# Eight blocks on eight cores: the layer norms of six linear-attention layers normalise the turned residual

## The chip, the cores and the metric

The kernel runs on all eight cores of one Trainium2 chip. Each core takes one of eight sequences of 256 tokens and 128 features, with all the weights, and talks to no other core. The metric is the device time of the slowest core, in microseconds (us); lower is better. TensorE multiplies matrices, VectorE and ScalarE work element by element, GpSimd does the rest, SyncE issues the loads and the two stores.

## The reference, cut to what matters

Eight blocks in a row, each with a residual. The change touches only the seventh, `_L1_attn_b_ref`: six layers of linear attention and an MLP.

```python
def _L1_attn_b_ref(x, ln1_w, ln1_b, wq, wk, wv, wo, bo, ln2_w, ln2_b, w1, w2):
    # DIM = 128, DEPTH = 6, HEADS = 8, FF_MULT = 4, LN_EPS = 1e-05
    for i in range(DEPTH):
        xn = _layernorm(x, ln1_w[i], ln1_b[i])
        q, k, v = heads(xn @ wq[i]), heads(xn @ wk[i]), heads(xn @ wv[i])
        q = softmax(q, axis=-1)          # over the 16 features of a head
        k = softmax(k, axis=-2)          # over the 256 tokens
        context = einsum('bhnd,bhne->bhde', k, v)
        attn = einsum('bhnd,bhde->bhne', q, context)
        x = merge(attn) @ wo[i] + bo[i] + x
        xn = _layernorm(x, ln2_w[i], ln2_b[i])
        hdn = xn @ w1[i]
        hdn = where(hdn >= 0, hdn, 0.01 * hdn)
        x = hdn @ w2[i] + x
    return x
```

The blocks before it are causal attention, a ternary MLP, linear attention, the MLP again, a block of Taylor-feature and sliding-window attention, and a mixture of experts; the mixture follows once more behind it. All data is float32.

## The kernel before

Every engine has its own list of instructions, written out by hand, and waits on semaphores. The phases follow one another in every list as A, F, B, f, C, D, E, d; `E` is the six layers, `e_layer(l)` on each engine. The 256 tokens are two tiles of 128 (`T = 2`), t = 0 and 1. TensorE writes into eight PSUM banks, which `claim` hands out in turn: a claim waits until the product that was there before has been read. `mm(o, lhsT, rhs)` is a product in float32, which the trace shows as two records; a `transpose` is a product with the identity and one record.

**The residual.** `z` holds x less its mean over the features, 128 columns, and in column 129 the mean. `center_outputs(l)` on VectorE makes the output weights `wo`, `w2` and the bias `bo` mean-free and puts the means into an extra column, so that z stays mean-free and a layer norm needs only the mean square. GpSimd adds the output bias to z (`z<-z,w_e`, semaphore `e_zb`) at some time between the first norm and the y products.

**A norm before the change** (tile t): VectorE adds the product to z; `sum_and_stats` takes the sum of squares with the epsilon (`zz`, `var_eps`); GpSimd raises it to the power -1/2 (`rstd`, one column); VectorE multiplies z by it (`tiled_apply`, `xn`, L929); TensorE turns it, since the next product wants features on the partitions (`ln_transpose`, L346); ScalarE for tile 0 (L1421) and VectorE for tile 1 (L956) copy it out of PSUM into `xnT`, multiplied by the norm's weight and with its bias added. There are two norms in each layer: the first ahead of q, k and v, the second ahead of the MLP. The stretch between two layers, with the first norm of the next one, is called the boundary here; layer 0's first norm takes its own way (`twin_apply`), which makes z too.

**Behind the first norm**: the key product turned (`e_kT`), the q and v products; VectorE takes the keys' maximum (`e_km`), ScalarE the exponential (`e_kTe`), TensorE turns it back (`e_k`), then context (`e_c`), key sums (`ones`), context times `wo` (`e_m`), the turned queries (`e_qT`) and the y products, which VectorE adds to z. **Behind the second norm**: eight up products (4 chunks of 128 hidden features by 2 tiles), ScalarE's leaky slope (`e_h`, in the region `probs`), eight down products, added to z.

**Dummies.** `keep_busy(o, n)` multiplies the identity by itself n times. Seven stand in each `ln_transpose`, ahead of the turn of tile 0, and two ahead of the y products. Nothing reads them.

## Time and profile before

| | |
|---|---|
| median of 3 runs | 210.3 us (209.66 to 211.38) |
| the profiled execution | 211.39 us, span of its slowest core (3) 209.7 us |
| spans of the other cores | 206.1 to 209.0 us |
| granted TensorE clock, mean of a core | 0.975 to 1.000; core 3: 0.988 |
| busy share on core 3 | TensorE 89%, VectorE 65%, ScalarE 43%, GpSimd 27% |
| instructions | 3814, of which TensorE 1365 products |

The span goes from the first to the last instruction of a core; the device time is longer by what lies around it. Shares are means over the whole span. The six layers lie between about 111 and 196 us.

### The profile page before, as it was taken

To read this page: it belongs to the slowest core of one execution; us is meant where nothing else is said; L and a number is where in the kernel's file an instruction comes from. 1 tells how busy PE (TensorE), PEld (TensorE's weight loads), DVE (VectorE), ACT (ScalarE), POOL (GpSimd) and SP (SyncE) were. 2 spreads that over 40 slices of the span, in tenths; PEclk is the share of its full clock that TensorE was granted. 3 is DMA by queue.
4 is the path that set the end of the run, shared out by engine and by line. 5 is a ranking of instruction groups with operands and counts; after the bars stand their busy time and mean duration, and the time that the engine had idled before them with its cause. 6 is when DMAs were issued, how large, how long until landed. Compare 5 with 4: busy or idle time off the path is not lost.

```text
span 209.7 us, 3814 instructions; the slowest of 8 cores (206.1 to 209.7 us)
## 1 busy us (share of the span) xinstructions
PE 186.5 (89%) x1365; PEld 158.8 (76%) x1365; DVE 136.1 (65%) x472; ACT 91.1 (43%) x232; POOL 56.0 (27%) x101
## 2 busy tenths in 40 slices
PE   6787999899789999999986897998989988989994
PEld 5676967798658668778975796887878867968892
DVE  2348659985852897854786576656666665763485
ACT  2351416722523599965663123223322331242671
POOL 4407522503521584200204221230231032212120
PEclk9999999999988999999999999999999999999998
DMA  4999993000000000000000000000000000000000
GB/s 94 330 291 331 341 330 111 2 3 2 0 3 0 0 0 3 2 3 0 3 0 0 0 3 0 2 0 5 0 0 3 0 0 2 3 0 0 3 0 25
DMA packets 1858, 9.93 MB, mean 47 GB/s; under 512 B 224, under 2 KB 880, under 8 KB 1456
## 3 DMA queue, kind: packets, MB, share of 16 engines
q1 hardware_dynamic: 1840, 9.69, 14.7%
q8 instruction: 11, 0.18, 0.4%
q14 instruction: 7, 0.06, 0.1%
HBM read 9.56 MB, written 0.13 MB: 46 GB/s over the span
## 4 chain that ended last, share of the span: by engine, by line
PE 54%; DVE 22%; issue 9%; ACT 7%; POOL 5%; DMA 2%; SPq 0%; DVEq 0%; POOLq 0%
PE ps L333 46%; POOL rstd L1726 3%; DVE turns L889 3%; PE ps L346 2%; DVE d_comb L1286 2%; DMA x<-in_x 2%; DVE z L889 2%; DVE xn L941 1%; ACT e_kTe L1623 1%; ACT xnT L1421 1%; DVE e_km L1338 1%; DVE b_kmax L1088 1%; DVE values L889 1%; PE ps L621 1%; DVE b_qsum L1107 1%
## 5 line engine op out<-in xcount | busy, mean ns | idle before, releaser
L333 PE MATMUL ps<-ident 128*128 128x128 f32 x328 | 45.8, 290 | 2.2 <-POOL ident L1668 1.6
L333 PEld LDWEIGHTS ps<-ident 128*128 128x128 f32 x328 | 42.8, 205 | 4.0 <-POOL ident L1668 1.6
L1726 POOL TENSOR_TENSOR rstd<-var_eps,neg_half 128x1 f32<-128x1 f32 (+1 forms) x26 | 14.7, 573 | 81.5 <-DVE var_eps L914 60.1
L1421 ACT ACTIVATE xnT<-ps,w_c 128x128 f32<-128x128 f32 x12 | 5.5, 458 | 33.1 <-PE ps L346 33.1
L333 PE MATMUL ps<-xnT,w_e 128*128 128x128 f32 x120 | 17.2, 288 | 1.4 <-ACT xnT L1421 1.1
L333 PEld LDWEIGHTS ps<-xnT,w_e 128*128 128x128 f32 x120 | 14.8, 190 | 3.8 <-issue 3.4
L346 PE MATMUL ps<-ident,xn 128*128 128x128 f32 x34 | 10.2, 312 | 7.0 <-DVE xn L941 4.2
L889 DVE TENSOR_TENSOR z<-ps,z 128x129 f32<-128x129 f32 x24 | 6.5, 290 | 12.5 <-PE ps L333 12.5
L346 PEld LDWEIGHTS ps<-ident,xn 128*128 128x128 f32 x34 | 4.7, 143 | 11.9 <-issue 5.7
L333 PE MATMUL ps<-w_e,probs 128*128 128x129 f32 x96 | 11.7, 275 | 0.0
L1643 ACT ACTIVATE probs<-ps 128x256 f32<-128x256 f32 x24 | 8.6, 383 | 7.1 <-PE ps L333 6.7
L333 PEld LDWEIGHTS ps<-w_e,probs 128*128 128x128 f32 x96 | 11.2, 192 | 0.0
L929 DVE TENSOR_SCALAR xn<-z,rstd 128x128 f32<-128x128 f32 x22 | 6.3, 287 | 6.0 <-POOL rstd L1726 5.4
L1419 ACT ACTIVATE xnT<-ps 128x128 f32<-128x128 f32 x5 | 1.4, 278 | 17.9 <-PE ps L346 17.9
L1445 ACT ACT_TABLE_LOAD x7 | 9.0, 1283 | 0.1
L956 DVE TENSOR_SCALAR xnT<-ps,w_c 128x128 f32<-128x128 f32 x12 | 4.9, 410 | 5.8 <-PE ps L346 5.8
L333 PE MATMUL ps<-w_d,values 128*128 128x128 f32 x64 | 8.1, 275 | 0.0
L333 PEld LDWEIGHTS ps<-w_d,values 128*128 128x128 f32 x64 | 7.9, 192 | 0.2
L1768 POOL TENSOR_TENSOR c_km<-c_kc,quarter 128x1024 fp32r<-128x1024 f32 x3 | 5.6, 1891 | 6.6 <-DVE c_kc L1169 6.6
L1726 POOL TENSOR_TENSOR root<-var_eps,pos_half 128x4 f32<-128x4 f32 x2 | 2.2, 1097 | 17.6 <-DVE var_eps L908 17.6
L889 DVE TENSOR_TENSOR probs<-ps,c_max 128x384 f32<-128x384 f32 (+1 forms) x12 | 6.8, 592 | 0.0
L1668 POOL TENSOR_SCALAR_AFFINE_SELECT turns<-turns 128x512 f32<-128x512 f32 x8 | 4.9, 639 | 6.6 <-ACT turns L1521 6.6
(268 smaller groups left out, 442.0 us busy)
## 6 DMA issues: line engine op xcount, KB each, us to landing
w_e<-in_w_e SPq DMA_DIRECT2D x1, 2505.0 KB, 28.0
w_b<-in_w_b SPq DMA_DIRECT2D x1, 2112.0 KB, 12.1
w_e<-in_w_e SPq DMA_DIRECT2D x1, 1670.0 KB, 21.1
w_e<-in_w_e SPq DMA_DIRECT2D x1, 835.0 KB, 15.8
w_d<-in_w_d SPq DMA_DIRECT2D x1, 776.0 KB, 14.0
w_f<-in_w_f SPq DMA_DIRECT2D x1, 512.0 KB, 5.2
w_c<-in_w_c SPq DMA_DIRECT2D x1, 396.5 KB, 11.8
w_a<-in_w_a SPq DMA_DIRECT2D x1, 192.0 KB, 3.5
```

What stands on the lines that cost most here:

```text
L333: return pe.matmul(o, lhsT, rhs, start=start, stop=stop, skip_group_check=True)
L346: pe.transpose(o[:, 0:P], xn[:, t, :], ident[:, :]).then_inc(S("ln_T"), 1)
L889: return dve.tensor_tensor(o, a, b, op)
L929: dve.tensor_scalar(xn[:, t, :], z[:, t, 0:P], rstd[:, t:t + 1], None, ALU.mult).then_inc(S("ln_xn"), 1)
L956: last = dve.tensor_scalar(xnT[:, tile_cols(t)], o, w_col, b_col, ALU.mult, ALU.add)
L1286: return dve.tensor_reduce(d_comb[:, t, :], d_he[:, t, :].rearrange("p (e f) -> p f e", e=NE), X, ALU.add)
L1421: last = act.activation(xnT[:, 0:P], o, ACT.Identity, bias=b_col, scale=w_col)
L1445: act.activation(table_use[:, :], neg_half[:, 0, 0:1], function)
L1643: act.activation(e_h[:, c, :], bank(("e_u", l, c))[:, 0:SEQ], ACT.Prelu, alpha=LEAKY)\
L1668: return pool.affine_select(out=o, in_=o, pattern=pattern, compare_op=op, fill=fill, base=base, channel_multiplier=mult)
L1726: return pool.tensor_tensor(o, a, half, ALU.pow)
L1768: pool.tensor_tensor(c_km[:, 4 * i:4 * i + 4, :], c_kc[:, i - 1, :].unsqueeze(1).to_broadcast([P, 4, SEQ]), quarter[:, :].unsqueeze(2).to_ ...
```

## The change

**The norm** (all but layer 0's first). TensorE turns z itself, without waiting for the power, and ScalarE copies the turned z out of PSUM with the norm's weight as the scale (`e_zw`, in the region `turns`). When GpSimd has the power (`e_rs`, one column per tile), TensorE multiplies: the column is read as a 128x128 matrix whose columns are all the same, times the identity, which writes the reciprocal deviation of token n into column n of every partition (`spread`; banks `e_R` at the boundary, `e_N` in the second norm). VectorE multiplies the two (`e_normalise`) into `xnT`.

**The second norm's turned z** is not turned after the addition. It is put together in PSUM, in two banks set aside for it (`zT`, banks 6 and 7; the ring of the others is 6 in this phase): a product of z with the identity, before attention is done (`residual`), and later a product of `e_m` with `e_qT`, added on top. Since z then must hold the output bias already, TensorE waits for `e_zb` ahead of `residual(0)`.

**Biases.** The first norm's bias is left out of the keys (constant over the tokens, it drops out of their softmax). Queries and values read a second copy of `xnT` with the bias added (`with_bias`, `e_xT`). The second norm's bias goes through `w1` as four products with one column (`e_bias`), which ScalarE copies into `e_cols` and uses as the bias of the slope activation.

**Dummies.** 2 ahead of the first spread and 1 ahead of the y products, 1 ahead of the second norm's spread; the 7 stay in layer 0's first norm and in the phases outside E. The semaphores of E's products become one, `e_product`. The up products take the order (0,0), (1,0), (2,0), (0,1), (1,1), (2,1), (3,0), (3,1) of chunk and tile.

TensorE, from the end of layer 0's down products to layer 1's key product, before: the dummies, the turns of the scaled tiles, the key products.

```order
L333 MATMUL ps<-ident 128x128 [waits ln_xT0]
L333 MATMUL ps<-ident 128x128 x6
L346 MATMUL ps<-ident,xn 128x128 [waits ln_xn]
L346 MATMUL ps<-ident,xn 128x128 [waits ln_xn,ln_xT1]
L333 MATMUL ps<-xnT,w_e 128x128 [waits ln_xT0,e_h,e_in1]
L333 MATMUL ps<-xnT,w_e 128x128 [waits ln_xT1]
```

And after:

```order
L836 MATMUL ps<-ident,z 128x128 [waits z_sum,e_h] x2
L350 MATMUL ps<-ident 128x128 [waits e_h]
L350 MATMUL ps<-ident 128x128
L350 MATMUL ps<-ident,e_rs 128x128 [waits e_rs]
L350 MATMUL ps<-ident,e_rs 128x128 [waits e_rs,e_h]
L350 MATMUL ps<-xnT,w_e 128x128 [waits e_xT,z_sum,e_in1]
L350 MATMUL ps<-xnT,w_e 128x128 [waits e_xT]
```

The turns wait for the addition alone (`z_sum`) and have moved ahead of the dummies; two products wait for the power.

TensorE, layer 1, from the dummies ahead of the y products to the first up products, before:

```order
L333 MATMUL ps<-ident 128x128 [waits e_k0,e_v]
L333 MATMUL ps<-ident 128x128
L333 MATMUL ps<-e_m,e_qT 128x129 [waits e_qT0,e_m]
L333 MATMUL ps<-e_m,e_qT 128x129 [waits e_qT1]
L333 MATMUL ps<-ident 128x128 [waits e_k1]
L333 MATMUL ps<-ident 128x128 x6
L346 MATMUL ps<-ident,xn 128x128 [waits ln_xn]
L346 MATMUL ps<-ident,xn 128x128 [waits ln_xn,e_ctx]
L333 MATMUL ps<-xnT,w_e 128x128 [waits e_qT1,e_qT0,ln_xT0,e_m,e_krec]
L333 MATMUL ps<-xnT,w_e 128x128
```

And after, where `w_c` holds the norm's bias and `e_qT,e_m` is the product that completes the turned z:

```order
L350 MATMUL ps<-ident 128x128 [waits e_ctx,e_k1]
L350 MATMUL ps<-e_m,e_qT 128x129 [waits e_qT0,e_m]
L350 MATMUL ps<-e_m,e_qT 128x129 [waits e_qT1]
L350 MATMUL ps<-e_qT,e_m 128x128 x2
L350 MATMUL ps<-w_c,w_e 128x1 [waits e_krec]
L350 MATMUL ps<-w_c,w_e 128x1 x3
L350 MATMUL ps<-ident 128x128 [waits e_m]
L350 MATMUL ps<-ident,e_rs 128x128 [waits e_rs]
L350 MATMUL ps<-ident,e_rs 128x128 [waits e_rs,e_qT0]
L350 MATMUL ps<-xnT,w_e 128x128 [waits e_bias,z_sum,e_xT,e_qT1]
L350 MATMUL ps<-xnT,w_e 128x128 [waits e_xT] x7
```

Between the y products and the first product that waits for the power there were seven dummies; now two completing products, four bias products and one dummy stand there.

VectorE at the same boundary, before:

```order
L889 TENSOR_TENSOR z<-ps,z 128x129 [waits e_d_mm]
L914 ISA zz,var_eps<-z 128x128 [waits z_sum]
L914 ISA var_eps 128x1
L929 TENSOR_SCALAR xn<-z,rstd 128x128 [waits ln_rs] x2
L956 TENSOR_SCALAR xnT<-ps,w_c 128x128 [waits ln_T]
L1338 TENSOR_REDUCE e_km<-ps 128x1 [waits e_kT_mm]
```

And after, where `turns` is `e_zw` as the input and the copy with the bias, `e_xT`, as the output:

```order
L947 TENSOR_TENSOR z<-ps,z 128x129 [waits e_product]
L971 ISA zz,e_var<-z 128x128 [waits z_sum]
L971 ISA e_var 128x1
L947 TENSOR_TENSOR xnT<-ps,turns 128x128 [waits e_product,e_zw]
L1382 TENSOR_SCALAR turns<-xnT,w_c 128x128 [waits e_xT]
L947 TENSOR_TENSOR xnT<-ps,turns 128x128 [waits e_product,e_zw]
L1382 TENSOR_SCALAR turns<-xnT,w_c 128x128 [waits e_xT]
L1401 TENSOR_REDUCE e_km<-ps 128x1 [waits e_product]
```

Two scalings and one copy have become two multiplications from PSUM, and a bias copy stands behind each of them; GpSimd's addition of the bias to z waits for `e_product` (the second turn) in place of `ln_xn`.

The diff, cut to its core (the semaphores' new names are left out where nothing else changes):

```diff
 TensorE, e_layer(l):
-                ln_transpose(u)
+                b2 = cols[:, 3 * DEPTH + l:3 * DEPTH + l + 1]
+                ring["banks"] = ALL_BANKS[:-T]
+                def spread(t, name, which, busy=0):
+                    o = claim(pe, (name, l, t), "e_xT", e_norm(l, which) + t + 1)
+                    keep_busy(o, busy)
+                    pe.wait_ge(S("e_rs"), e_norm(l, which) + t + 1)
+                    done(mm(o[:, 0:P], e_rs[:, t:t + 1].to_broadcast([P, P]), ident[:, :]))
+                if l == 0:
+                    ln_transpose(LN_OF["E"])
+                else:
+                    for t in range(T):
+                        o = claim(pe, ("e_T", l, t), "e_zw", e_norm(l, 0) + t + 1)
+                        pe.wait_ge(S("z_sum"), 2 * T * l - T + t + 1)
+                        done(pe.transpose(o[:, 0:P], z[:, t, 0:P], ident[:, :]))
+                    spread(0, "e_R", 0, 2)
+                    spread(1, "e_R", 0)
...
-                    mm(o[:, 0:P], xnT[:, tile_cols(t)], wq).then_inc(S("e_q_mm"), 1)
+                    pe.wait_ge(S("e_xTb"), T * l + t + 1)
+                    done(mm(o[:, 0:P], e_xT[:, tile_cols(t)], wq))
...
+                zT = [claim(pe, ("e_z", l, t), "e_zw", e_norm(l, 1) + t + 1, (ALL_BANKS[t - T],)) for t in range(T)]
+                def residual(t):
+                    mm(zT[t][:, 0:P], z[:, t, 0:P], ident[:, :], True, False)
+                pe.wait_ge(S("e_zb"), l + 1)
+                residual(0)
                 for t in range(T):
                     o = claim(pe, ("e_k", l, t), f"e_k{t}", l + 1)
                     pe.wait_ge(S("e_kexp"), l + 1)
...
+                residual(1)
...
-                keep_busy(sums[0], 2)
+                keep_busy(sums[0], 1)
...
-                ln_transpose(u + 1)
+                for t in range(T):
+                    done(mm(zT[t][:, 0:P], e_m[:, 0:P], e_qT[:, tile_cols(t)], False, True))
+                o = claim(pe, ("e_bias", l), "e_bias", l + 1)
+                for c in range(NF):
+                    last = mm(o[:, c:c + 1], w1[:, tile_cols(c)], b2)
+                done(last)
+                spread(0, "e_N", 1, 1)
+                spread(1, "e_N", 1)
...
 VectorE:
-                    dve.tensor_scalar(xn[:, t, :], z[:, t, 0:P], rstd[:, t:t + 1], None, ALU.mult).then_inc(S("ln_xn"), 1)
+            def e_normalise(l, which, t):
+                name = ("R", "N")[which]
+                dve.wait_ge(S("e_zw"), e_norm(l, which) + t + 1)
+                dve.wait_ge(S("e_product"), e_product(l, f"{name}{t}"))
+                tt(xnT[:, tile_cols(t)], bank((f"e_{name}", l, t))[:, 0:P], e_zw[:, tile_cols(t)], ALU.mult)\
+                    .then_inc(S("e_xT"), 1)
...
+                def with_bias(t):
+                    dve.tensor_scalar(e_xT[:, tile_cols(t)], xnT[:, tile_cols(t)], b_col, None, ALU.add)\
+                        .then_inc(S("e_xTb"), 1)
                 if l == 0:
...
-                else:
-                    tiled_apply(u)
-                ln_turned(u, col(0), col(1))
-                if l == 0:
+                    ln_turned(u, cols[:, 0:1])
+                    with_bias(0)
+                    with_bias(1)
                     twin_inner(u)
+                else:
+                    e_normalise(l, 0, 0)
+                    with_bias(0)
+                    e_normalise(l, 0, 1)
+                    with_bias(1)
...
 ScalarE:
+                def turned(name, which):
+                    for t in range(T):
+                        act.wait_ge(S("e_product"), e_product(l, f"{name}{t}"))
+                        act.activation(e_zw[:, tile_cols(t)], bank((f"e_{name}", l, t))[:, 0:P], ACT.Copy,
+                                       scale=col(2 * which)).then_inc(S("e_zw"), 1)
...
-                ln_out(u + 1, col(2), col(3))
+                turned("z", 1)
+                act.wait_ge(S("e_product"), e_product(l, "bias"))
+                act.activation(e_cols[:, l % 2, :], bank(("e_bias", l))[:, 0:NF], ACT.Copy).then_inc(S("e_bias"), 1)
+                act.wait_ge(S("e_bias"), l + 1)
                 for c in range(NF):
-                    act.activation(e_h[:, c, :], bank(("e_u", l, c))[:, 0:SEQ], ACT.Prelu, alpha=LEAKY)\
+                    act.activation(e_h[:, c, :], bank(("e_u", l, c))[:, 0:SEQ], ACT.Prelu,
+                                   bias=e_cols[:, l % 2, c:c + 1], alpha=LEAKY)\
...
 GpSimd:
-                pool.wait_ge(S(f"e_in{E_LOAD_OF[l]}"), 16)
-                pool.wait_ge(S("ln_xn"), xn_count(u + 1))
+                    pool.wait_ge(S("e_product"), e_product(l, "T1"))
                 pool.wait_ge(S("e_out"), l + 1)
```

## Rows read from the trace of the kernel before

**Rows 1.** The page: chain that ended last; groups of instructions (busy, mean ns).
```profile
PE 54%; DVE 22%; issue 9%; ACT 7%; POOL 5%; DMA 2%; SPq 0%; DVEq 0%; POOLq 0%
...
L1421 ACT ACTIVATE xnT<-ps,w_c 128x128 f32<-128x128 f32 x12 | 5.5, 458 | 33.1 <-PE ps L346 33.1
...
L889 DVE TENSOR_TENSOR z<-ps,z 128x129 f32<-128x129 f32 x24 | 6.5, 290 | 12.5 <-PE ps L333 12.5
```

**Rows 2.** Timeline, boundary of layers 0 and 1: start, length (us), engine, instruction, count.
```profile
123.72 0.29 DVE L889 TENSOR_TENSOR z<-ps,z 128x129 f32<-128x129 f32 x1 [0.98 <-PE ps L333]
123.97 1.73 PE L333 MATMUL ps<-ident 128*128 128x128 f32 x14
...
124.43 1.09 POOL L1726 TENSOR_TENSOR rstd<-var_eps,neg_half 128x1 f32<-128x1 f32 x2 [4.96 <-DVE var_eps L914]
...
125.55 0.29 DVE L929 TENSOR_SCALAR xn<-z,rstd 128x128 f32<-128x128 f32 x1 [0.25 <-POOL rstd L1726]
...
125.97 0.69 POOL L1800 TENSOR_TENSOR z<-z,w_e 128x258 f32<-128x258 f32 x1 [0.46 <-issue]
...
126.33 0.41 DVE L956 TENSOR_SCALAR xnT<-ps,w_c 128x128 f32<-128x128 f32 x1 [0.49 <-PE ps L346]
...
127.32 0.42 DVE L1338 TENSOR_REDUCE e_km<-ps 128x1 f32<-128x256 f32 x1 [0.58 <-PE ps L333]
...
138.08 0.29 DVE L889 TENSOR_TENSOR z<-ps,z 128x129 f32<-128x129 f32 x1 [0.97 <-PE ps L333]
```

**Rows 3.** Timeline, second norm and MLP of layer 0.
```profile
116.49 0.37 ACT L1636 ACTIVATE e_m<-ps,e_krec 128x129 f32<-128x129 f32 x1 [1.66 <-PE ps L333]
...
116.59 0.67 PE L333 MATMUL ps<-ident 128*128 128x128 f32 x4
116.60 0.29 DVE L1372 COPY e_qT<-ps 128x128 f32<-128x128 f32 x1 [0.29 <-PE ps L834]
...
117.10 0.62 PE L333 MATMUL ps<-e_m,e_qT 128*128 128x129 f32 x4
...
117.60 0.49 DVE L889 TENSOR_TENSOR z<-ps,z 128x129 f32<-128x129 f32 x2 [0.71 <-PE ps L333]
...
118.38 1.09 POOL L1726 TENSOR_TENSOR rstd<-var_eps,neg_half 128x1 f32<-128x1 f32 x2 [4.70 <-DVE var_eps L914]
...
120.28 2.06 PE L333 MATMUL ps<-xnT,w_e 128*128 128x128 f32 x16
...
121.26 1.50 ACT L1643 ACTIVATE probs<-ps 128x256 f32<-128x256 f32 x4 [1.12 <-PE ps L333]
...
122.18 1.95 PE L333 MATMUL ps<-w_e,probs 128*128 128x129 f32 x16
```

**Rows 4.** Timeline, keys and attention of layers 0 and 1.
```profile
115.30 0.50 PE L333 MATMUL ps<-ones,probs 128*128 128x1 f32 x4
...
127.78 0.47 ACT L1623 ACTIVATE e_kTe<-ps,e_km 128x256 f32<-128x256 f32 x1 [1.48 <-DVE e_km L1338]
...
129.16 0.68 PE L333 MATMUL ps<-probs 128*128 128x128 f32 x4 [0.34 <-ACT probs L1633]
```

**Rows 5.** VectorE's L941 (durations in ns); timeline, start of the kernel.
```profile
L941 DVE TENSOR_SCALAR xn<-x,mv,rstd x4: 343/620/1089, 6.1 to 27.7; 128x128 f32<-128x128 f32 x4
...
5.98 0.95 POOL L1688 MEMSET b_ctx<- 128x1024 f32 x1
6.06 1.16 DVE L941 TENSOR_SCALAR xn<-x,mv,rstd 128x128 f32<-128x128 f32 x2 [0.83 <-POOL rstd L1726]
```

**Rows 6.** Timeline, layer 0: GpSimd's z addition and the key turns.
```profile
113.00 0.69 POOL L1800 TENSOR_TENSOR z<-z,w_e 128x258 f32<-128x258 f32 x1 [1.46 <-DVE z L941]
...
114.02 0.43 PE L818 MATMUL ps<-ident,e_kTe 128*128 128x128 f32 x2 [0.22 <-ACT e_kTe L1623]
```

**Rows 7.** Busy time by stretch: PE, PEld, DVE, ACT, POOL, granted clock, DMA.
```profile
60.00:66.00 6.00, 5.95 (x24) 3.92 (x24) 2.41 (x13) 1.39 (x4) 1.82 (x3) 0.72 0.00 0
```

**Rows 8.** The page: granted TensorE clock, tenths, in 40 slices of the span.
```profile
PEclk9999999999988999999999999999999999999998
```

More of the change, by code:

```diff
@@ L72, in x_sum_before, with e_product, e_norm @@
     return T * (PHASES.index(key) - 1) + tile + 1
-TILED = range(LN_OF["E"] + 1, LN_OF["E"] + 2 * DEPTH)
 def var_count(u):
-    return sum(T if v in TILED else 1 for v in range(u + 1))
+    return u + 1
 def rstd_count(u):
-    return sum(T if v in TILED else 1 for v in range(u + 1) if v not in (LN_OF[key] for key in "FfCE"))
+    return sum(v not in (LN_OF[key] for key in "FfCE") for v in range(u + 1))
 def xn_count(u):
     return T * (u - (u > LN_OF["D"]))
+E_PRODUCTS = {name: i + 1 for i, name in enumerate((
+    "T0", "T1", "R0", "R1", "kT", "q0", "q1", "v", "k0", "k1", "c", "ks", "m", "qT0", "qT1", "y0", "y1", "z0", "z1",
+    "bias", "N0", "N1", "u0", "u1", "u2", "u3", "d0", "d1"))}
+def e_product(l, name):
+    return len(E_PRODUCTS) * l + E_PRODUCTS[name] - E_PRODUCTS["R1"]
+def e_norm(l, which):
+    return T * (2 * l + which - 1)
 def hybrid_program(nc, w, out):
@@ L251, in hybrid_program @@
         e_krec = sb("e_krec", [P, 1])
+        e_cols = sb("e_cols", [P, 2, NF])
+        e_var = sb("e_var", [P, T])
+        e_rs = sb("e_rs", [P, T])
+        take = carve(turns)
+        e_zw, e_xT = take(SEQ), take(SEQ)
         e_ctx = sb("e_ctx", [P, P])
@@ L858, in e_layer @@
                     if c == NF - 1:
-                        last.then_inc(S("e_d_mm"), 1)
+                        done(last)
             phase_a()
@@ L869, in _ @@
                 e_layer(l)
+            ring["banks"] = ALL_BANKS
             moe(1, "d")
@@ L955, in ln_turned @@
                 else:
-                    last = dve.tensor_scalar(xnT[:, tile_cols(t)], o, w_col, b_col, ALU.mult, ALU.add)
+                    last = dve.tensor_scalar(xnT[:, tile_cols(t)], o, w_col, None, ALU.mult)
                 last.then_inc(S(f"ln_xT{t}"), 1)
@@ L1420, in ln_out @@
                 else:
-                    last = act.activation(xnT[:, 0:P], o, ACT.Identity, bias=b_col, scale=w_col)
+                    last = act.activation(xnT[:, 0:P], o, ACT.Copy, scale=w_col)
                 last.then_inc(S("ln_xT0"), 1)
```

148 lines of the change are left out of this document (74 added, 74 removed).

## The prediction, made before the change was run

> **What bounds the kernel now.** I read the page first. The chain that ended last gives TensorE 54%, VectorE 22%, ScalarE 7% and GpSimd 5% [rows 1]: a relay between engines, in which TensorE is the longest runner. DMA has 2% of it, so loads can be left out. Then I read the timeline of the six layers. They repeat every 14.36 us (the addition of the down product begins at 123.72 and at 138.08, and so on to the last layer), so one layer gives them all; I use the boundary between layers 0 and 1 [rows 2] and the second norm of layer 0 [rows 3]. In both the reader is to follow one token tile from the addition of the residual to the turned, normalised tile `xnT`. At the boundary tile 1 decides: power ends at 124.43+1.09 = 125.52, scaling `xn` runs 125.55 to 125.84, the turn on TensorE follows, then VectorE's `xnT` 126.33 to 126.74, and `e_km` starts at 127.32, 0.58 after that. In the second norm tile 0 decides: TensorE runs 16 records of the up product from 120.28 and 16 of the down product from 122.18 without a gap, so whatever brings the first up product forward brings the layer's end forward.
>
> **Prices.** Two records make one f32 product. The 16 records from 120.28 to 122.18 give 0.119 us each, so a product occupies the queue for 0.24. A product's start to its consumer's start is 0.50 (117.10 to 117.60) [rows 3]. VectorE's addition from PSUM with an SBUF operand takes 0.29 [rows 1]; the new multiplication has that form. A VectorE instruction starts about 0.03 after what it waits for (125.52 to 125.55), and two that do not wait stand 0.2 apart (two of 0.29 took 0.49 together).
>
> **Boundary norm (five times).** Removed from tile 1's path: `xn`, the turn, and a 0.41 copy: 1.22 us from 125.52 to 126.74. In its place: the spreading product, up to 0.06 to be released, 0.50 to its consumer, and 0.29 for the multiplication: 0.85, which would put `xnT` at 126.37, a gain of 0.37. The turn of z and its scaling copy on ScalarE lie beside the power: the additions end at 124.01 and, with one sum of squares between them, about 0.55 later, so the turns end about 124.9 and both copies, at about 0.37 each (the e_m copy, same form, takes that [rows 3]), by 125.35, before the first spread is out. Two things eat at the 0.37. First, `with_bias(0)` stands between the two multiplications in VectorE's queue. Two dummies follow the second turn (about 124.74 to 125.21), so the first spread starts 125.21 though the power was ready at 124.97; multiplication 0 runs 125.71 to 126.00, the bias addition starts 126.03, and multiplication 1 cannot start before 126.24: it ends 126.53, and 0.21 is left. Second, GpSimd. Its addition of the output bias to z (0.69 long) waited for `xn` of tile 1 and started at 125.97 [rows 2]; it now waits only for the turns and so follows the power, from about 125.55 to 126.25, right where the bias addition wants to run. The trace has that meeting: at 6.06 us a VectorE tensor-scalar from SBUF to SBUF began while a GpSimd memset ran from 5.98 for 0.95, and one such instruction took 1089 ns against 343 for the shortest of its kind [rows 5]: it finished 0.22 after the memset. With 0.22 after 126.25 the bias copy ends about 126.47, and the multiplication queued behind it about 126.5 to 126.75. I take 126.6, between the two: gain 0.14. Bounds: 0.37 if neither obstacle holds, -0.1 if the stall adds 0.3 to the 126.53.
>
> The Trainium skill (SBUF — State Buffer, section Who interferes with whom) states that a VectorE tensor-scalar in a two-port mode and a GpSimd instruction exclude each other for the whole instruction, while a VectorE instruction with one SBUF input outside these modes is free. The 1089 ns agree; by that rule the multiplications from PSUM pass unhindered and only the bias copy is held. Without the rule the term would be 0.21 instead of 0.14, so the sum 0.35 us better.
>
> **The first half's other additions** are filler that I cost at nothing, and here is the cover. The query and value products now read the second copy; its first half is there by about 126.5 and its second by 126.95, while TensorE reaches them at about 126.85 and 127.1. The residual product of tile 0 (0.24) is queued ahead of the turns of the exponentiated keys: the q and v products, eight records, occupy 0.95 behind the key products, and the turns must wait for the 0.47 us exponential that started at 127.78 [rows 4] anyway, so TensorE has some 0.3 free. Residual 1 falls in the 0.34 that TensorE waits for the key copy before the context product [rows 4]. If either cover fails, 0.1 to 0.24 per layer is lost.
>
> **Second norm (six times).** First, one dummy instead of two ahead of the y products: these wait now for two dummies until 117.10, though `e_qT` of tile 0 ends at 116.89; they can start at about 117.01, 0.09 earlier. From there TensorE's queue holds y (4 records), residual-completing products (4), slope bias (8), a dummy (2), then the spread: 18 x 0.118 = 2.12, so the first spread starts 119.13, although its power (118.38+0.53, less 0.09) is ready at 118.82. The one-column products are no cheaper: four such records took 0.50 [rows 4]. Multiplication 0 then runs 119.63 to 119.92, and the up product starts 0.14 later, 120.06, against 120.28: gain 0.22. Tile 1 is ready by 120.25, and the new order asks for it only after three products (0.72). Bounds: 0.1 if a one-column record costs 0.135 each, 0.45 if it costs half (then 0.24 of the queue's 0.31 excess goes with it). ScalarE's first slope activation comes one product later (it began 0.98 after the up products, at 121.26) and is perhaps 0.09 longer (a pointer operand: the `xnT` activation with two took 0.458 [rows 1], the copy above with one 0.37); it ends 1.7 after the start of the up products, and the down product asks for it at 1.9: covered by 0.2.
>
> **Layer 0 (once)** keeps the old norm. Both bias copies (0.21 apart) now stand on VectorE ahead of the two instructions that write z, so z is written about 0.3 later; GpSimd's z addition, 113.00 [rows 6], starts about 113.3 and ends 114.0, and the first residual product waits for it ahead of the key turns, which start at about 114.35 instead of 114.02. Loss 0.3; bounds 0.1 and 0.5.
>
> **Sum.** 5 x 0.14 + 6 x 0.22 - 0.3 = 1.7; one layer in six shows its y products 0.13 later behind the dummies than the rest, which adds 0.1: 1.8 us. The profiled execution took 211.39 (span 209.7 and 1.7 around it) and goes to 209.6. The median of the three runs is 210.3, 1.1 below it; the same saving gives **208.5 us**, 0.9% less. The unknown sizes reach from 5 x (-0.1) + 6 x 0.1 - 0.5 = -0.4 (210.7) to 5 x 0.37 + 6 x 0.45 - 0.1 = 4.45 (205.8). About 1% is what a measurement of this kernel can tell from no change.
>
> **Rivals.**
> *The short path pays in full* (17%). The bias copy does not hold the second multiplication, and the one-column products run at half price. For: in the second norm the power is ready 0.3 before TensorE gets to the spread, so every record saved there pays. Against: [rows 4, 5]. 205.8 to 207; I name 206.3.
> *The norms are only re-arranged* (20%): the held copy and the queued bias products consume what the shorter path gives; it does not do what it says. 5 x 0 + 6 x 0.1 - 0.5 = 0.1: 210.2. For it speaks that each of these shifts is a few tenths against stalls of the same size.
> *The clock falls in the layers* (10%), the one on the slow side. Now 7 dummies stand ahead of each turn; the change leaves 2 or 1, and in the 2.6 us from 123.97 the full-width records fall from 18 to 14. Before, the granted clock dips only in two of the page's 40 slices, ahead of the layers [rows 8]; the stretch 60 to 66 us shows 0.72, a spell at the 1.2 GHz level instead of 2.4 which loses 6 x 0.28 = 1.7 us if TensorE bounds it [rows 7]. It came after stretches in which TensorE waited between small products. One spell cancels the gain (210.2), two give 211.9, and from the third on the kernel is slower by over 1%: 208.5 + 3 x 1.7 = 213.6, which is the time I name for this case. Against: the sparsest stretch of a layer, from the key turns to the y products, has about 14 full-width records in 3.4 us and never brought a fall; the new boundary is no sparser, and the residual products fill that very stretch.
>
> **How the numbers follow.** Forecast 208.5, 53%, its own range 207.4 to 209.6. Under a gain of 1% lies 208.2: 16 of the 17 and 24 of the 53 are faster. The range 206.2 to 210.9 leaves out the clock's case and the far end of the first rival. Faster by over 1%: 0.40; within 1%: 0.51; slower by over 1%: 0.09.
>
> **What would show it.** At a boundary: `e_km` about 0.14 closer to the additions' start (3.60 now), GpSimd's z addition directly behind the power, and the bias copy longer than 0.29 beside it, which would confirm the stall. In the second norm: first spread on TensorE directly behind the dummy and not behind the power; z addition to the up product 2.55 instead of 2.68. A layer period of 14.0 instead of 14.36. Layer 0: key turns at +0.3. I am wrong if the period stays, if a granted clock below 1 shows up after 111 us, or if the up and down products no longer run without a gap.

## The result, and the profile after

The changed kernel took 209.39 us in the median of 13 runs, the kernel before 211.29 in the median of 13: ratio 0.993, 95% interval [0.9906, 0.9955]. The ratio compares the runs as a whole; the two medians alone would give 0.991. The profiled execution took 209.39 against 211.39, with a span of 207.7 us on its slowest core. By the ratio that is 0.7% less where 0.9% was forecast (208.5 from the 210.3 of the three runs known then), and inside the range. A few executions of some kernels ran 5 to 10% longer, with a lower granted clock on the cores of one die, and are left out of every figure here.

The page of the changed kernel: granted clock in 40 slices, then groups of instructions (busy, mean ns). Its line of shares by engine adds up to 46% only, so the shares aren't compared with [rows 1]; the page's groups are.

```profile
PEclk9999799999999999999999999999999999999999
...
L1717 ACT ACTIVATE probs<-ps,e_cols 128x256 f32<-128x256 f32 x24 | 9.4, 475 | 12.7 <-PE ps L350 12.7
L947 DVE TENSOR_TENSOR xnT<-ps,turns 128x128 f32<-128x128 f32 x22 | 6.4, 290 | 12.6 <-PE ps L350 12.6
L947 DVE TENSOR_TENSOR z<-ps,z 128x129 f32<-128x129 f32 x24 | 6.4, 290 | 12.5 <-PE ps L350 12.5
```

The residual addition from PSUM still takes 290 ns, the new multiplication of the same form takes 290 too, and ScalarE's slope activation with a bias 475, where the one without took 383 on the page before (four within 1.50 in [rows 3]). On this core the clock dips once before the layers; in the layers it is full on all eight cores.

The timeline of the boundary of layers 0 and 1 in the changed kernel (start, length, engine, instruction, count, idle time before it), against [rows 2]:

```profile
123.56 0.29 DVE L947 TENSOR_TENSOR z<-ps,z 128x129 f32<-128x129 f32 x1 [0.98 <-PE ps L350]
...
124.26 1.09 POOL L1801 TENSOR_TENSOR e_rs<-e_var,neg_half 128x1 f32<-128x1 f32 x2 [4.75 <-DVE e_var L971]
...
125.12 0.84 PE L350 MATMUL ps<-ident,e_rs 128*128 128x128 f32 x4
125.32 0.69 POOL L1876 TENSOR_TENSOR z<-z,w_e 128x258 f32<-128x258 f32 x1
...
125.61 0.29 DVE L947 TENSOR_TENSOR xnT<-ps,turns 128x128 f32<-128x128 f32 x1 [0.89 <-PE ps L350]
125.94 0.29 DVE L1382 TENSOR_SCALAR turns<-xnT,w_c 128x128 f32<-128x128 f32 x1
...
127.00 0.42 DVE L1401 TENSOR_REDUCE e_km<-ps 128x1 f32<-128x256 f32 x1 [0.26 <-PE ps L350]
...
137.57 0.29 DVE L947 TENSOR_TENSOR z<-ps,z 128x129 f32<-128x129 f32 x1 [1.00 <-PE ps L350]
```

The layer's period is 137.57 - 123.56 = 14.01 us; it was 14.36. From the addition to `e_km` there are 3.44 us, before 3.60. GpSimd's z addition (125.32) now follows the power, and VectorE's bias copy (125.94) starts just before it ends and takes its usual 0.29: the longer record that the prediction named as the sign of the stall did not come.

The second norm and the MLP of layer 0 in the changed kernel, against [rows 3]:

```profile
116.64 0.29 DVE L1435 COPY e_qT<-ps 128x128 f32<-128x128 f32 x1 [0.29 <-PE ps L887]
...
117.08 0.68 PE L350 MATMUL ps<-e_m,e_qT 128*128 128x129 f32 x4
...
117.65 0.49 DVE L947 TENSOR_TENSOR z<-ps,z 128x129 f32<-128x129 f32 x2 [0.71 <-PE ps L350]
...
118.05 0.95 PE L350 MATMUL ps<-w_c,w_e 128*128 128x1 f32 x8
...
118.42 1.09 POOL L1801 TENSOR_TENSOR e_rs<-e_var,neg_half 128x1 f32<-128x1 f32 x2 [4.78 <-DVE e_var L971]
...
119.16 0.95 PE L350 MATMUL ps<-ident,e_rs 128*128 128x128 f32 x4
...
119.66 0.29 DVE L947 TENSOR_TENSOR xnT<-ps,turns 128x128 f32<-128x128 f32 x1 [1.10 <-PE ps L350]
...
120.09 2.02 PE L350 MATMUL ps<-xnT,w_e 128*128 128x128 f32 x16
...
121.95 2.01 PE L350 MATMUL ps<-w_e,probs 128*128 128x129 f32 x16
```

The eight one-column records (118.05) stand between the y products and the spread; the spread starts at 119.16 behind the dummy, while the power of tile 0 is ready near 118.97. From the z addition to the up products there are 2.44 us, before 2.68.

Layer 0's keys in the changed kernel, against [rows 6], and layer 1's, against [rows 4]:

```profile
112.74 0.42 DVE L1401 TENSOR_REDUCE e_km<-ps 128x1 f32<-128x256 f32 x1
112.96 0.69 POOL L1876 TENSOR_TENSOR z<-z,w_e 128x258 f32<-128x258 f32 x1 [1.80 <-issue]
...
113.79 0.46 PE L350 MATMUL ps<-ident,z 128*128 128x128 f32 x2 [0.40 <-POOL z L1876]
...
114.09 0.38 PE L866 MATMUL ps<-ident,e_kTe 128*128 128x128 f32 x2
```

```profile
127.46 0.47 ACT L1694 ACTIVATE e_kTe<-ps,e_km 128x256 f32<-128x256 f32 x1 [2.22 <-DVE e_km L1401]
...
127.70 0.39 PE L350 MATMUL ps<-ident,z 128*128 128x128 f32 x2
...
128.08 0.42 PE L866 MATMUL ps<-ident,e_kTe 128*128 128x128 f32 x2
```

The keys' maximum in layer 0 of the kernel before:

```profile
112.94 0.43 DVE L1338 TENSOR_REDUCE e_km<-ps 128x1 f32<-128x256 f32 x1
```

In layer 0 the residual product (113.79) waits 0.40 for GpSimd's z addition and the key turns stand behind it. The keys' maximum is late too: it starts 1.85 after the turns of the first norm (112.74 against 110.89), before the change 1.69 (112.94 against 111.25). In layer 1 the turns (128.08) follow the exponential (127.46 + 0.47) as they did before: 0.15 behind its end, both residual products in the shade.

Split by four points of the chain, the period reads (layer 1, us):

| stretch | before | after | gain | forecast |
|---|---|---|---|---|
| down product's addition to `e_km` | 3.60 | 3.44 | 0.16 | 0.14 |
| `e_km` to the y products' addition | 4.66 | 4.67 | -0.01 | 0.09 |
| that addition to the first up product | 2.67 | 2.44 | 0.23 | 0.13 |
| first up product to the down product's addition | 3.43 | 3.46 | -0.03 | 0 |
| period | 14.36 | 14.01 | 0.35 | 0.36 |

### The profile page after: what moved, and what is told of

It reads as the page before. It is cut to its first block and busy times, and to the rows that moved or that the text cites. A ratio compares the mean times of both kernels' runs of the same rounds, so it can differ in the third digit from the quotient of the medians.

```text
span 207.7 us, 3875 instructions; the slowest of 8 cores (203.9 to 207.7 us)
## 1 busy us (share of the span) xinstructions
PE 188.5 (91%) x1359; PEld 160.0 (77%) x1359; DVE 134.6 (65%) x473; ACT 95.4 (46%) x249; POOL 55.7 (27%) x101
## 5 line engine op out<-in xcount | busy, mean ns | idle before, releaser
L350 PE MATMUL ps<-ident 128*128 128x128 f32 x194 | 30.5, 297 | 2.3 <-POOL ident L1743 1.6
L350 PEld LDWEIGHTS ps<-ident 128*128 128x128 f32 x194 | 26.9, 208 | 3.7 <-POOL ident L1743 1.6
L1801 POOL TENSOR_TENSOR e_rs<-e_var,neg_half 128x1 f32<-128x1 f32 x22 | 11.9, 550 | 60.8 <-DVE e_var L971 60.8
L1717 ACT ACTIVATE probs<-ps,e_cols 128x256 f32<-128x256 f32 x24 | 9.4, 475 | 12.7 <-PE ps L350 12.7
L947 DVE TENSOR_TENSOR xnT<-ps,turns 128x128 f32<-128x128 f32 x22 | 6.4, 290 | 12.6 <-PE ps L350 12.6
L1686 ACT ACTIVATE turns<-ps,w_c 128x128 f32<-128x128 f32 x22 | 7.4, 366 | 13.5 <-PE ps L836 8.1
L350 PE MATMUL ps<-ident,e_rs 128*128 128x128 f32 x44 | 9.3, 293 | 0.5
L1694 ACT ACTIVATE e_kTe<-ps,e_km 128x256 f32<-128x256 f32 x6 | 2.8, 474 | 12.7 <-DVE e_km L1401 12.7
L350 PEld LDWEIGHTS ps<-ident,e_rs 128*128 128x128 f32 x44 | 6.6, 189 | 2.3 <-issue 2.3
L363 PE MATMUL ps<-ident,xn 128*128 128x128 f32 x12 | 3.6, 329 | 3.6 <-DVE xn L992 3.6
```

The source lines that it names most:

```text
L350: return pe.matmul(o, lhsT, rhs, start=start, stop=stop, skip_group_check=True)
L363: pe.transpose(o[:, 0:P], xn[:, t, :], ident[:, :]).then_inc(S("ln_T"), 1)
L947: return dve.tensor_tensor(o, a, b, op)
L1686: act.activation(e_zw[:, tile_cols(t)], bank((f"e_{name}", l, t))[:, 0:P], ACT.Copy, scale=col(2 * which)).then_inc(S("e_zw"), 1)
L1694: act.activation(e_kTe[:, :], bank(("e_kT", l))[:, 0:SEQ], ACT.Exp, bias=e_km[:, :])\
L1717: act.activation(e_h[:, c, :], bank(("e_u", l, c))[:, 0:SEQ], ACT.Prelu, bias=e_cols[:, l % 2, c:c + 1], alpha=LEAKY)\
```

## The experiments

Each stands as an edit of the changed kernel unless it says otherwise. Starts are compared within the layer, since what comes before the layers shifts by a few tenths from execution to execution.

**No dummies at the boundary.**

```diff
-                    spread(0, "e_R", 0, 2)
+                    spread(0, "e_R", 0)
```

> The changed kernel without the two dummies ahead of the first spreading product at the five boundaries; everything else as it is. In the changed kernel's trace (layer 1) power 0 is ready near 124.82 and the spread starts at 125.12 behind the dummies; the bias copy of tile 0 runs 125.94 to 126.23, GpSimd's z addition 125.32 to 126.01, and e_km starts 3.44 after the addition of the down product. Theory A (the queue decides, GpSimd's addition holds nothing): spread 0, multiplication 0 and the bias copy come about 0.2 earlier, the copy keeps 0.29, multiplication 1 is then released by its own spread: e_km at 3.30, the layer period 14.01 goes to 13.87. Theory B (the meeting with GpSimd, as forecast): the bias copy now begins in the middle of GpSimd's z addition, its record grows to 0.45 or more and ends no earlier than the addition's end plus 0.2; e_km stays at 3.44, the period at 14.01. Theory C (dummies keep the clock): a granted clock below 1 somewhere after 111 us.

Measured: one run of 209.31 us, period 13.94 (expected 13.87 by A, 14.01 by B). The timeline at the boundary of layers 1 and 2, rows of VectorE and GpSimd and the two spreads:

```profile
137.78 0.29 DVE L947 TENSOR_TENSOR z<-ps,z 128x129 f32<-128x129 f32 x1 [1.00 <-PE ps L350]
...
138.49 1.09 POOL L1801 TENSOR_TENSOR e_rs<-e_var,neg_half 128x1 f32<-128x1 f32 x2 [4.78 <-DVE e_var L971]
...
139.19 1.00 PE L350 MATMUL ps<-ident,e_rs 128*128 128x128 f32 x4
139.55 0.69 POOL L1876 TENSOR_TENSOR z<-z,w_e 128x258 f32<-128x258 f32 x1
...
139.75 0.29 DVE L947 TENSOR_TENSOR xnT<-ps,turns 128x128 f32<-128x128 f32 x1 [0.80 <-PE ps L350]
140.08 0.29 DVE L1382 TENSOR_SCALAR turns<-xnT,w_c 128x128 f32<-128x128 f32 x1
...
141.16 0.43 DVE L1401 TENSOR_REDUCE e_km<-ps 128x1 f32<-128x256 f32 x1 [0.26 <-PE ps L350]
```

The bias copy (140.08) now starts in the last quarter of GpSimd's z addition (139.55 to 140.24) and keeps its 0.29; `e_km` stands 3.38 behind the addition at 137.78. Multiplication 0 came only 0.08 earlier: it starts 0.71 behind the end of the power (138.49 + 0.55), not 0.56 as forecast. The spread starts 0.15 behind the power, and its reader 0.56 behind the spread; where the spread follows the dummies in the queue (125.12 to 125.61 in the changed kernel) that second distance is 0.49. So a spread that TensorE has to be released for reaches its reader later. Neither A nor B fits; the two runs with an extra copy, below, decide about the exclusion.

**Bias copies behind both multiplications.**

```diff
                     e_normalise(l, 0, 0)
-                    with_bias(0)
                     e_normalise(l, 0, 1)
+                    with_bias(0)
                     with_bias(1)
```

> The changed kernel with VectorE's order at the boundary altered: both multiplications first, then both bias copies (before: multiplication, copy, multiplication, copy). Theory A (the copy in the queue delays multiplication 1, by about 0.14): multiplication 1 is released by its spread, e_km starts 3.30 instead of 3.44 after the down product's addition, period 13.87; the query products wait up to 0.1 for the copies but are not on the path. Rival: the copies are needed as soon as the key product is done, so what multiplication 1 wins the queries lose: e_km earlier, but e_kTe to the context product longer by the same, period 14.01.

Measured: 209.29 us in one run, period 13.95. The same boundary:

```profile
137.69 0.29 DVE L947 TENSOR_TENSOR z<-ps,z 128x129 f32<-128x129 f32 x1 [1.00 <-PE ps L350]
...
138.40 1.09 POOL L1801 TENSOR_TENSOR e_rs<-e_var,neg_half 128x1 f32<-128x1 f32 x2 [4.78 <-DVE e_var L971]
...
139.75 0.29 DVE L947 TENSOR_TENSOR xnT<-ps,turns 128x128 f32<-128x128 f32 x1 [0.89 <-PE ps L350]
...
140.20 0.29 DVE L947 TENSOR_TENSOR xnT<-ps,turns 128x128 f32<-128x128 f32 x1 [0.16 <-PE ps L350]
...
141.07 0.42 DVE L1401 TENSOR_REDUCE e_km<-ps 128x1 f32<-128x256 f32 x1 [0.19 <-PE ps L350]
```

Multiplication 1 starts 0.45 behind multiplication 0 instead of 0.53, and `e_km` 3.38 behind the addition of 137.69. The copy between them cost 0.06, not 0.14: without it multiplication 1 is released by its own spread, which starts once the second power ends (139.49) and reaches it 0.71 later (140.20). The query products did not become a wait: from `e_km` to the y products' addition there are 4.67 to 4.70 us, in the changed kernel 4.66 to 4.67.

**Slope-bias products twice.**

```diff
-                for c in range(NF):
+                for c in list(range(NF)) * 2:
                     last = mm(o[:, c:c + 1], w1[:, tile_cols(c)], b2)
```

> The changed kernel with the four one-column slope-bias products of each layer issued twice (eight more records a layer, ahead of the second norm's spread). Theory A (TensorE's queue, not the power, sets the second norm): each record costs what it costs now, 8 x 0.12: the first up product comes 0.95 later after the z addition (3.39 instead of 2.44), period 14.96. Rival (the power or ScalarE sets it, the products lie in slack): less than 0.5.

Measured: 220.72 us in one run, and two kinds of layers on the slowest core: from one `e_km` to the next 16.72 (with layer 0's own start), 16.48, 14.91, 16.48 and 16.48. Timeline of TensorE in layer 0, and busy time by stretches of 3 us (the number before the last two is the granted clock):

```profile
116.80 1.84 PE L350 MATMUL ps<-w_c,w_e 128*128 128x1 f32 x16
...
119.74 3.61 PE L350 MATMUL ps<-xnT,w_e 128*128 128x128 f32 x16 [0.32 <-DVE xnT L947]
```

```profile
120.00:123.00 3.00, 3.00 (x16) 3.00 (x16) 1.81 (x3) 1.26 (x3) 0.00 (x0) 0.50 0.00 0
...
153.00:156.00 3.00, 3.00 (x29) 3.00 (x28) 1.77 (x3) 1.57 (x4) 0.00 (x0) 1.00 0.00 0
```

In layers 2 and 5 the clock held (the expectation of the next run counts one fall too many: it was four layers of six on this core). There the eight extra records cost 0.90, 0.11 each: the queue does set the second norm, and a one-column record costs as much of it as a full one. In the other four the granted clock fell to 0.50 (the 1.2 GHz level) behind the sixteen one-column records, and the sixteen records of the up products took 3.61 us instead of 2.02. Such a fall cost 16.48 - 14.91 = 1.57. The other cores run the same instructions and differ: two of them show four falls in the layers as well, the other five only two each. So these records bring a fall often, and not in every layer.

**The same eight records at full width.**

```diff
-                spread(0, "e_N", 1, 1)
+                spread(0, "e_N", 1, 5)
```

> The changed kernel with five dummies instead of one ahead of the second norm's spread: eight more records of full width (128 columns) in each layer, at the place where the run with doubled slope-bias products had eight more of one column. That run had a layer period of 14.91 where the granted clock stayed at 1.00 and 16.48 where it fell to 0.50 behind them (five layers of six). Theory A (what pulls the clock down is that the records have one column, not that there are more of them or that the next products come later): period 14.96 in every layer, granted clock 1.00 from 111 us on. Rival (the longer layer or the later power brings the fall): 16.5 in most layers here too.

Measured: 215.65 us in one run, period 14.91 in every layer, and the granted clock 1.00 where it had fallen. Busy time in the first of the same stretches:

```profile
120.00:123.00 3.00, 2.68 (x24) 2.52 (x23) 2.00 (x5) 0.41 (x2) 0.00 (x0) 1.00 0.00 0
```

Theory A: eight more records lengthen the layer by 0.90 either way, but the clock fell only where they had one column, and with full width on none of the eight cores. The full-width records also multiply the identity and not the weights; that this plays no part is not shown.

**Second norm's z turned after the addition.** ScalarE copies the slope bias first and the turned z behind it.

```diff
-                def residual(t): ...
-                pe.wait_ge(S("e_zb"), l + 1)
-                residual(0)
...
-                residual(1)
...
-                for t in range(T):
-                    done(mm(zT[t][:, 0:P], e_m[:, 0:P], e_qT[:, tile_cols(t)], False, True))
                 for c in range(NF):
                     last = mm(o[:, c:c + 1], w1[:, tile_cols(c)], b2)
                 done(last)
+                for t in range(T):
+                    pe.wait_ge(S("z_sum"), 2 * T * l + t + 1)
+                    done(pe.transpose(zT[t][:, 0:P], z[:, t, 0:P], ident[:, :]))
```

> The changed kernel with the second norm's turned z no longer put together in PSUM while attention runs: no residual products, no completing products; instead z is turned after the addition (one record per tile), and these turns stand behind the four slope-bias products. Theory A (the early turning is worth nothing, since the power takes longer than addition, turn and copy; its eight records per layer are only queue): the queue ahead of the spread falls from 18 to 16 records, the spread is then released by the power at about 119.05 instead of 119.16, a period of 13.9 instead of 14.01, and layer 0 wins back the 0.4 that its key turns waited for GpSimd's z addition: 5 x 0.1 + 0.1 + 0.4 = 1.0 us less in all. Rival (turning early is what pays): the turned z comes too late for the multiplication, period 14.2 or more.

Measured: 209.38 us in one run, period 13.99, and from the turns of layer 0's first norm to its y products' addition 6.51 us, in the changed kernel 6.76, before the change 6.35. In layer 2:

```profile
146.58 1.06 POOL L1795 TENSOR_TENSOR e_rs<-e_var,neg_half 128x1 f32<-128x1 f32 x2 [6.44 <-DVE e_var L965]
...
147.19 1.06 PE L350 MATMUL ps<-ident,e_rs 128*128 128x128 f32 x4
...
147.78 0.29 DVE L941 TENSOR_TENSOR xnT<-ps,turns 128x128 f32<-128x128 f32 x1 [1.07 <-PE ps L350]
```

The period is 0.02 better, not 0.1: the spread (147.19) is released by the power (146.58 + 0.53), and multiplication 0 follows 0.59 behind it instead of 0.50. But it is not worse either. By these traces, completing the turned z in PSUM while the power runs is worth nothing against turning it afterwards, and cost layer 0 a quarter of a microsecond.

**Fewer dummies in the kernel before.**

```diff
-                ln_transpose(u)
+                ln_transpose(u, 7 if l == 0 else 2)
...
-                keep_busy(sums[0], 2)
+                keep_busy(sums[0], 1)
...
-                ln_transpose(u + 1)
+                ln_transpose(u + 1, 5)
```

> The kernel before with only the dummies reduced: 2 instead of 7 ahead of the first norm's turns of layers 1 to 5, 1 instead of 2 ahead of the y products, 5 instead of 7 in the second norm. Theory A (the gain of the change comes from the shorter path, not from fewer dummies): at the boundary only tile 0's turn comes 0.1 earlier, tile 1 decides, and the y products wait for e_m and e_qT anyway: layer period 14.30 to 14.36. Rival (the dummies were in the way): 14.0 to 14.2, most of what the change brought. A fall of the granted clock behind 111 us would show in either as steps of about 1.5 us.

Measured: 211.37 us in the profiled run, period 14.35 to 14.36, the clock full in the layers. Taking dummies away moves nothing in the kernel before; the gain is that of the shorter path.

**No dummies in the layers at all.**

```diff
-                    spread(0, "e_R", 0, 2)
+                    spread(0, "e_R", 0)
...
-                keep_busy(sums[0], 1)
...
-                spread(0, "e_N", 1, 1)
+                spread(0, "e_N", 1)
```

> The changed kernel without any of the dummies in the layers (2 at the boundary, 1 ahead of the y products, 1 ahead of the second norm's spread); layer 0's first norm keeps its seven. Theory A (they are only filler): boundary as in the run without the boundary dummies (period 13.94), second norm at most 0.03 better since the spread is then released by the power and a released product reaches its reader 0.09 later than one that follows in the queue: 13.92. Theory C (they hold the clock): granted clock 0.50 for some 3 us in several layers, 1.5 us each, 215 us or more.

Measured: 210.27 us in the profiled run, period 14.05 to 14.14 and once 15.46. Timeline of layer 1's y products, and the stretch of the fall:

```profile
129.87 0.29 DVE L1434 COPY e_qT<-ps 128x128 f32<-128x128 f32 x1 [0.29 <-PE ps L887]
...
130.39 0.68 PE L350 MATMUL ps<-e_m,e_qT 128*128 128x129 f32 x4 [0.36 <-DVE e_qT L1434]
```

```profile
176.00:178.00 2.00, 2.00 (x11) 2.00 (x11) 1.93 (x4) 0.27 (x1) 0.00 (x0) 0.50 0.00 0
```

Both theories miss. Without the dummy ahead of it the first y product starts 0.23 behind the end of `e_qT` (129.87 + 0.29), with it 0.15 (116.64 + 0.29 to 117.08 in the changed kernel); the layer got no shorter but about 0.1 longer than without the boundary dummies alone. And three of the eight cores show one fall of the clock each in the six layers (1.41 us for the period of 15.46), where the changed kernel shows none on any.

**An extra copy inside GpSimd's z addition.** Both kernels have no boundary dummies; the copy computes nothing that is used.

```diff
                     e_normalise(l, 0, 0)
+                    dve.tensor_scalar(xn[:, 0, :], ident[:, :], b_col, None, ALU.add)
                     with_bias(0)
```

> The changed kernel without the boundary dummies, and with one more VectorE tensor-scalar of 128x128 from SBUF to SBUF between multiplication 0 and the bias copy of tile 0 (it adds the bias column to the identity and writes a buffer that nothing reads in this phase). It starts about 0.2 after multiplication 0, wholly inside GpSimd's z addition (0.69 long, begun 0.2 before multiplication 0), while the bias copy met only its last 0.16. Theory B (GpSimd's two-input addition shuts VectorE out, as the memset at 6 us did): the extra copy's record grows from 0.29 to 0.45 or more and nothing of it ends before the addition does. Theory A (this addition does not shut it out): 0.29, the bias copy 0.2 later than without it, e_km at most 0.1 later.

and at its start:

```diff
+                    dve.wait_ge(S("e_rs"), e_norm(l, 0) + T)
+                    dve.tensor_scalar(xn[:, 0, :], ident[:, :], b_col, None, ALU.add)
                     e_normalise(l, 0, 0)
                     with_bias(0)
```

> The changed kernel without the boundary dummies, and with an extra VectorE tensor-scalar of 128x128 from SBUF to SBUF that waits for the second power and so starts with GpSimd's z addition (0.69 long), ahead of multiplication 0. In the run with the extra copy behind multiplication 0 it took 0.36 where 0.28 is usual and ended 0.08 after the addition. Theory B (GpSimd's addition shuts the copy out until it ends): a record of 0.7 or an end at the addition's end plus 0.08, multiplication 0 held behind it, e_km about 0.4 later than in the run without boundary dummies (3.38 after the down product's addition goes to 3.8). Theory A (no exclusion): 0.29 and e_km at most 0.1 later.

Measured: 210.26 and 212.8 us in one run each. The second also has falls of the clock in the layers, one or two on seven of the eight cores, though each layer has only its usual eight one-column records. The timelines at the boundary of layers 1 and 2, the first kernel:

```profile
139.97 0.69 POOL L1877 TENSOR_TENSOR z<-z,w_e 128x258 f32<-128x258 f32 x1
...
140.38 0.36 DVE L1395 TENSOR_SCALAR xn<-ident,w_c 128x128 f32<-128x128 f32 x1
...
140.66 0.27 DVE L1382 TENSOR_SCALAR turns<-xnT,w_c 128x128 f32<-128x128 f32 x1
```

and the second:

```profile
139.99 0.69 POOL L1878 TENSOR_TENSOR z<-z,w_e 128x258 f32<-128x258 f32 x1
140.06 0.70 DVE L1395 TENSOR_SCALAR xn<-ident,w_c 128x128 f32<-128x128 f32 x1 [0.66 <-POOL e_rs L1803]
...
140.68 0.28 DVE L947 TENSOR_TENSOR xnT<-ps,turns 128x128 f32<-128x128 f32 x1
...
142.06 0.42 DVE L1403 TENSOR_REDUCE e_km<-ps 128x1 f32<-128x256 f32 x1 [0.26 <-PE ps L350]
```

The copy that begins in the middle takes 0.36 (355 to 361 ns in all five layers), the one that begins with the addition 0.70 (700 to 704 ns). Both end 0.08 after GpSimd's addition does (that ends at 140.66 and 140.68), with multiplication 0 of the second kernel held behind it, `e_km` 3.83 behind the down product's addition at 138.23. Theory B holds: GpSimd's z addition shuts a VectorE tensor-scalar from SBUF to SBUF out until it ends. Yet the change escapes it. By these two runs a copy ends no earlier than 0.08 after GpSimd's addition, and the bias copy of the changed kernel would not have: it ends 126.23 where the addition ends 126.01.

**The two small savings together**, timed beside the changed kernel itself. The first kernel takes the edits of the runs `turn_after_addition` and `bias_copies_last`, the second also that of `no_boundary_dummies`; the third is the changed kernel unaltered.

> Both edits that saved a little by the traces together: the second norm's z turned after the addition, behind the slope-bias products, and VectorE's bias copies behind both multiplications. Theory (the terms add): period 13.99 - 0.06 = 13.93, layer 0 better by 0.25; against the changed kernel 0.6 us less, against the kernel before a ratio near 0.990. Rival (another engine is met): no better than the changed kernel, 0.993.

> As the run before it, and without the two boundary dummies. Theory (once the copies stand last, multiplication 1 is released by its own spread and that by the power, so spread 0 may come when it likes): the same period to 0.02, ratio near 0.990. Rival (fewer full-width records bring falls of the granted clock on some core, and the time is the slowest core's): 0.993 or more, with a clock below 1 on some core between 120 and 196 us.

> The changed kernel itself, beside the two before it on one chip: ratio 0.991 to 0.995 to the kernel before, layer period 14.01 to 14.02.

Ratios to the kernel before: 0.9907 [0.9876, 0.9937], 0.9887 [0.986, 0.9913], and 0.9925 [0.9897, 0.9953] for the changed kernel (7, 6 and 8 runs). Periods 13.92, 13.90 and 14.01 us, all six layers 82.49, 82.37 and 83.22 us, and in the profiled execution of each the clock 1.00 on all eight cores between 120 and 196 us. The second has the lowest ratio, 0.4% below the changed kernel's; the intervals overlap, so what is shown is what the traces show, 0.1 us per layer and 0.25 in layer 0, and not the ranking by time. The rival for the second, falls of the clock, did not come in its trace: this kernel can do without the two boundary dummies while the two others stay.

## Why the prediction was right, point by point

The forecast (faster, by 1.8 us of 210.3) held, and the mechanism in the main; several of its terms did not. The ratio's interval covers 0.9914. The layers, from the turns of layer 0's first norm to the last addition to z, took 84.83 us before and 83.20 after: 1.63 less. On the eight cores they took 84.68 to 84.88 before and 83.19 to 83.25 after, so the gain is on every core. The medians differ by 1.9 and the profiled spans by 2.0 (209.7 and 207.7), and 0.36 of the latter lie ahead of the layers, where the change does nothing (the turns start at 111.25 and 110.89; among cores of one execution that start varies by over 3 us). That the medians come so near the 1.8 is in part luck.

**Boundary norm**, forecast 0.14, measured 0.16. The amount is right by luck: both subtractions from the 0.37 came out smaller, and one was missing. The step "with 0.22 after 126.25 the bias copy ends about 126.47" failed: the exclusion exists (the runs with an extra copy), but it releases VectorE 0.08 after GpSimd's addition and not 0.22, and the copy met only the last 0.07 of it and was not held: nothing instead of 0.07. The copy in the queue cost 0.06 instead of the 0.16 between 0.37 and 0.21. What took their place is the release of TensorE: "up to 0.06 to be released, 0.50 to its consumer" came out as 0.71 from the end of the power to the multiplication in the run with the copies last. That is 0.15 more than 0.56. The multiplications from PSUM passed GpSimd's addition unhindered, as forecast: the one at 125.61 lies inside it (125.32 to 126.01) and took 0.29.

**Second norm**, forecast 0.22, measured 0.22 without the MLP and 0.19 with it. The queue of 18 records is as computed: 117.08 to 119.16 is 2.08 for 2.12, and the doubled products confirm that it binds and that a one-column record is no cheaper. The step "they can start at about 117.01, 0.09 earlier" brought nothing at the addition: the y product, now released by `e_qT` and `e_m` instead of following dummies, started at 117.08, and its reader 0.57 later instead of 0.50. What the table shows missing there came back behind the addition, since the queue counts from the y products: from their start to the first up product there are 3.01 us, before 3.18, forecast 3.05.

**MLP.** "Covered by 0.2" was too generous. The slope activation is 0.09 longer as forecast and ends 1.7 after the start of the up products, as forecast; but the down products' first weight load comes 1.85 behind the up products' first, before 1.82: 0.03 a layer lost. That load (121.91) starts 0.12 behind the activation's end (121.32 + 0.475), and in the queue it was due 0.09 behind that end, so the release, which the forecast had left out, is what shows. This is argued from the times and not tried.

**Layer 0**, forecast 0.3, measured 0.41 at the y products' addition. The mechanism is as described for one part: z is written behind both bias copies, GpSimd's addition and the residual product wait in turn. With the residual products gone 0.25 comes back. The other 0.16 took a way that the prediction did not see: VectorE has both copies and both writes of z ahead of `e_km`, which starts 1.85 instead of 1.69 after the turns although the key products start 0.10 earlier (111.76 against 110.89, before 112.22 against 111.25).

**The rivals.** The clock did not fall in the changed kernel, but the case is nearer than its 10% suggest: four more one-column products in a layer bring it in two to four layers of six, three cores of eight show a fall when all dummies go, and seven when the boundary dummies go and an extra copy holds VectorE up. The prediction's argument against it misread a length: from the key turns to the y products there are 3.1 us (114.02 to 117.10), not 3.4. The re-arranged norms (210.2) and the full payment (206.3) are excluded by the period.

Added up over all layers, the boundaries gave 0.76, the second norms 1.37 from the y addition on, and 0.11 came between `e_km` and that addition (0.13 that one layer of the kernel before had in excess, less 0.02); the MLP took 0.19 and layer 0 0.41. That is 1.64, against 1.63 read over the whole stretch and 1.8 forecast.

## What to carry to other kernels

When a step that waits is replaced by a shorter one, price the release too: here a TensorE product that had to be released by another engine reached its reader some 0.15 us later than was reckoned from one that followed another in the queue, out of a 0.37 us gain. Before moving work ahead of a wait to have it ready, ask what the wait hides anyway: turning z afterwards cost fewer records and lost nothing, and did not make an early engine wait for a late one in the first layer. Where products of one column follow each other, look at the granted clock behind them, and on every core: here sixteen records in a row brought falls of 1.57 us in two to four layers of six, and none where half of them had full width.

## What the runs showed of the hardware

- The granted clock of TensorE fell to 0.50 behind sixteen one-column records in a row (in four layers of six on three cores and in two on the other five, 1.57 us each), and never behind the same number of records with eight of them at full width. With the changed kernel's eight one-column records it stayed full in the layers; with these eight and no dummies it fell once on three of eight cores, and without the boundary dummies and with `e_km` held back by 0.4 once or twice on seven.
- While GpSimd adds two SBUF operands (0.69 us), a VectorE tensor-scalar from SBUF to SBUF is held, and its profile record shows the hold as length (0.70 instead of 0.29), not as idle time; the next instruction starts at GpSimd's end. A copy that began 0.53 into the addition kept its 0.29. The Trainium skill (SBUF — State Buffer, section Who interferes with whom) has this exclusion as one that lasts for the whole instruction, and these two runs agree. By that rule GpSimd's one-column power would hold a VectorE tensor-scalar from SBUF to SBUF too, and there the measurement differs: in the kernel before, the scaling of tile 0 started as the second power did, and all 22 took the same (L929; ns, minimum, median, maximum):

```profile
L929 DVE TENSOR_SCALAR xn<-z,rstd x22: 285/286/289, 119.0 to 191.4; 128x128 f32<-128x128 f32 x22
```
